# Head sums on TensorE in two pieces of eight values in place of four of four, with a new order of all stages

**Profiler page.** How to read it: one execution, slowest core, us unless ns; L and a number is a source line. 1 busy time by engine, 2 the same in 40 slices (tenths; PEclk the granted TensorE clock), 3 DMA queues, 4 the chain that set the end, 5 groups by cost and what they waited for, 6 DMA issues and landing times.

```text
span 1650.1 us, 28458 instructions
## 1 busy us (share of the span) xinstructions
PE 1595.5 (97%) x9762; PEld 1244.4 (75%) x9762; DVE 1502.5 (91%) x2359; ACT 1059.5 (64%) x2121; POOL 1358.2 (82%) x722
## 2 busy tenths in 40 slices
PE   5879999999999999999999999999999999999977
PEld 5757777877777787777778777777877777887756
DVE  5489999999999999999999999999999999999991
ACT  3347666776766677666667676666767666676543
POOL 4578888988888898888889888888988888898751
PEclk8989999999999999999999999999999999999999
DMA  8344565554456555445545544555544465554440
GB/s 272 72 79 78 114 133 119 114 115 100 102 116 133 115 118 109 99 102 124 132 112 123 102 100 105 127 126 111 128 97 99 106 131 121 113 125 100 86 86 26
DMA packets 169453, 184.51 MB, mean 112 GB/s; under 512 B 19424, under 2 KB 154208, under 8 KB 169184
## 3 DMA queue, kind: packets, MB, share of 16 engines
q1 hardware_dynamic: 155488, 144.95, 43.5%
q0 software_dynamic: 5120, 20.98, 4.7%
q10 hardware_dynamic: 8704, 16.78, 2.8%
HBM read 29.53 MB, written 16.78 MB: 28 GB/s over the span
## 4 chain that ended last, share of the span: by engine, by line
PE 83%; POOL 5%; ACT 3%; DMA 3%; DVE 3%; SPq 2%; issue 2%; POOLq 0%; DVEq 0%; ACTq 0%
PE W L893 32%; PE W L1068 14%; PE W L1083 7%; PE O L1050 7%; PE R L893 5%; PE W L971 4%; PE W L987 4%; PE W L900 3%; POOL kv L424 2%; SPq L353 2%; DMA vB<-vT 2%; PE W L1092 2%; PE W L1038 1%; PE W L1030 1%; DMA wv_s<-in_wv 1%
## 5 line engine op out<-in xcount | busy, mean ns | idle before, releaser
L835 DVE TENSOR_TENSOR_SCAN state<-DK,state,kv 128x256 f32<-128x256 f32 x1024 | 688.7, 729 | 21.7 <-POOL kv L424 20.0
L424 POOL TENSOR_TENSOR kv<-vB,kT 128x1024 f32<-128x1024 f32 x256 | 604.6, 2369 | 25.8 <-DMA vB<-vT 18.0
L413 POOL TENSOR_TENSOR mx<-mx,xT 128x1024 f32<-128x1024 f32 x160 | 350.6, 2191 | 153.4 <-DVE mx L807 153.0
L845 DVE TENSOR_TENSOR state<-state,R 128x1024 f32<-128x1024 f32 x256 | 303.7, 1207 | 21.5 <-PE R L893 20.5
L1068 PE MATMUL W<-wo_s,yT 128*128 128x512 f32 x512 | 233.4, 599 | 0.7 <-POOL yT L446 0.7
L893 PE MATMUL W<-mx,wg_s 128*128 128x256 f32 x1024 | 231.6, 379 | 0.0
L893 PE MATMUL W<-mx,wv_s 128*128 128x256 f32 x1024 | 226.3, 379 | 0.1
L807 DVE TENSOR_TENSOR mx<-W,delta 128x512 f32<-128x512 f32 x320 | 209.6, 680 | 14.9 <-PE W L971 14.9
L893 PEld LDWEIGHTS W<-mx,wg_s 128*128 128x128 f32 x1024 | 194.7, 190 | 26.5
L893 PEld LDWEIGHTS W<-mx,wv_s 128*128 128x128 f32 x1024 | 192.2, 190 | 25.1 <-issue 0.3
L1068 PEld LDWEIGHTS W<-wo_s,yT 128*128 128x128 f32 x512 | 95.5, 196 | 99.3 <-issue 98.4
(11 more groups left out here) (115 smaller groups left out, 2955.4 us busy)
## 6 DMA issues: line engine op xcount, KB each, us to landing
vB<-vT SPq DMA_DIRECT2D x1024, 128.0 KB, 3.3
out_h<-h ACTq DMA_DIRECT2D x32, 512.0 KB, 5.1
zs<-zs SPq DMA_DIRECT2D x32, 64.0 KB, 1.9
state<-in_wx SPq DMA_DIRECT2D x1, 1280.0 KB, 7.9
h<-in_tok,idx_u POOLq DMA_INDIRECT x64, 5.8
wv_s<-in_wv SPq DMA_DIRECT2D x1, 1024.0 KB, 16.2
state<-in_w_ffn_t SPq DMA_DIRECT2D x1, 1024.0 KB, 18.7
state<-in_w_ffn SPq DMA_DIRECT2D x1, 1024.0 KB, 21.0
```

What stands on the lines that cost most here:

```text
L413: nc.gpsimd.tensor_tensor(m, m, xT[:, n.off % 2, :, 1:TB + 1], ALU.add).then_inc(p_add, 1)
L424: nc.gpsimd.tensor_tensor(kv[:, at:at + 2, :, :], vB[:, slot:slot + 2, :, :], kT[:, j.off % 2:j.off % 2 + 1, :, :].to_broadcast([P, 2, HH, ...
L835: ins = nc.vector.tensor_tensor_scan(state[:, v, hh, 1:TB + 1], d_t[:, hh, :], kv[:, v % KVRING, hh, :], state[:, v, hh, 0:1], ALU.mult, A ...
L845: nc.vector.tensor_tensor(s, s, R[:, :].rearrange("p (m a t) -> p m a t", m=1, a=HH).to_broadcast([P, 2, HH, TB]), ALU.mult)\
```

**Starting point.**

| what | value |
|---|---|
| time, median of 3 runs | 1652.31 us (1651.59 to 1653.04) |
| the profiled execution's time | 1652.09 us |
| its span | 1650.1 us |
| TensorE matmul busy | 1595.5 us (97%) |
| VectorE busy | 1502.5 us (91%) |
| GpSimd busy | 1358.2 us (82%) |
| ScalarE busy | 1059.5 us (64%) |
| chain that ended last | TensorE 83%, GpSimd 5%, ScalarE, DMA and VectorE 3% each |

**Reference program.**

```python
h = W[x] + A[x] @ B                                   # token rows and a low-rank part
# attention with a recurrent state, on _layernorm(h)
def step(S, inp):
    rt, kt, vt, dt = inp
    kv = kt[..., :, None] * vt[..., None, :]
    ot = jnp.einsum('bhk,bhkv->bhv', rt, S + bonus[None, :, :, None] * kv)
    return (S * dt[..., :, None] + kv, ot)
_, o = jax.lax.scan(step, S0, (r_t, k_t, v_t, decay))
on = (o - mean) * jax.lax.rsqrt(var + EPS) * gn_w + gn_b
h = h + (on * (gh * sigmoid(gh))) @ Wo
h = h + ffn(_layernorm(h))                            # binarised weight, bias
```

**Change tried.** The diff without the list:

```diff
@@ -571,7 +571,7 @@
                 if j.off % PER_SEQ == 0:
                     return
                 act.wait_ge(v_scan, j.times(HV, VG * (m + 1) - HV))
-                act.wait_ge(pe_red, j.times(VT, m + 1 - VT))
+                act.wait_ge(pe_red, j.times(2, m // 2 - 1))
                 nc.scalar.activation(state[:, VG * m:VG * m + VG, :, 0:1], state[:, VG * m:VG * m + VG, :, TB:TB + 1], ACT.Copy).then_inc(a_c, 1)
 
             def x_turned(n, i):
@@ -820,7 +820,7 @@
                 if v % VG == 0:
                     if j.off % PER_SEQ == 0:
 
-                        wait(dve, pe_red, j.times(VT, v // VG + 1 - VT))
+                        wait(dve, pe_red, j.times(2, v // (2 * VG) - 1))
                         nc.vector.memset(state[:, v:v + VG, :, 0:1], 0.0).then_inc(v_c, 1)
                         dve.wait_ge(v_c, VT * (j.off // PER_SEQ) + v // VG + 1)
                     else:
@@ -859,7 +859,7 @@
             def sum_o(j, i):
 
                 dve.wait_ge(p_bv, j.times(1, 1))
-                dve.wait_ge(pe_red, j.times(VT, 2 * i + 2))
+                dve.wait_ge(pe_red, j.times(2, i + 1))
                 o = ob[:, j.off % 2, 2 * i:2 * i + 2, :]
                 nc.vector.tensor_tensor(o, o, O[i][:, :].rearrange("p (m t) -> p m t", m=2), ALU.add).then_inc(v_ob, 1)
 
@@ -1039,17 +1039,16 @@
                                            start=(hh == 0), stop=(hh == HH - 1))
                 ins.then_inc(f, 1)
 
-            def reduce_heads(j, m):
-
-                if m % 2 == 0:
-
-                    wait(pe, v_ob, j.times(2, m // 2 - 1))
-                pe.wait_ge(v_p, j.times(PAIRS, VG // 2 * (m + 1)))
-                for hh in range(HH):
-                    for vi in range(VG):
-                        ins = nc.tensor.matmul(O[m // 2][NH * vi:NH * vi + NH, (m % 2) * TB:(m % 2) * TB + TB],
-                                               head_sel[:, hh, 0, :], state[:, VG * m + vi, hh, 0:TB],
-                                               start=(hh == 0), stop=(hh == HH - 1), tile_position=(0, NH * vi))
+            def reduce_heads(j, i):
+
+                wait(pe, v_ob, j.times(2, i - 1))
+                pe.wait_ge(v_p, j.times(PAIRS, VG * (i + 1)))
+                for m in (2 * i, 2 * i + 1):
+                    for hh in range(HH):
+                        for vi in range(VG):
+                            ins = nc.tensor.matmul(O[i][NH * vi:NH * vi + NH, (m % 2) * TB:(m % 2) * TB + TB],
+                                                   head_sel[:, hh, 0, :], state[:, VG * m + vi, hh, 0:TB],
+                                                   start=(hh == 0), stop=(hh == HH - 1), tile_position=(0, NH * vi))
                 ins.then_inc(pe_red, 1)
 
             def variance(t, _):
```

More of the change, by code:

```diff
@@ L45 @@
 SCHEDULE = [
[L46 to L74, removed]
+    ("dv_scan", 6, -39), ("pe_yT", 0, -15), ("act_v", 0, -47), ("gp_kv", 1, -55), ("dv_lora", 0, -37),
@@ new lines @@
+    ("sp_spread", 1, -22), ("pe_yT", 1, -15), ("act_yT", 0, -49), ("dv_lora", 1, -37), ("dv_prod", 1, -39),
+    ("pe_red", 0, -14), ("act_yT", 1, -49), ("gp_sq", 0, -56), ("dv_scan", 7, -39), ("sp_spread", 2, -22),
+    ("dv_h2", 0, -40), ("pe_ffn", 0, -15), ("act_v", 1, -47), ("dv_zg", 0, -38), ("gp_kv", 2, -55), ("pe_ffn", 1, -15),
+    ("act_mx0", 0, -46), ("dv_mus", 4, -38), ("sp_spread", 3, -22), ("dv_mus", 5, -38), ("pe_z", 0, -12), ("act_f", 0, -49),
+    ("gp_gather", 0, -53), ("dv_scan", 8, -39), ("pe_fT", 0, -15), ("act_d", 0, -47), ("dv_scan", 9, -39),
@@ new lines @@
+    ("sp_spread", 4, -22), ("dv_h2", 1, -40), ("pe_fT", 1, -15), ("act_c", 0, -47), ("gp_add", 0, -54), ("dv_prod", 2, -39),
+    ("dv_prod", 3, -39), ("sp_spread", 5, -22), ("pe_red", 1, -14), ("act_f", 1, -49), ("dv_mus", 6, -38),
+    ("gp_kv", 3, -55), ("pe_zr", 0, -12), ("act_c", 1, -47), ("dv_scan", 10, -39), ("dv_scan", 11, -39),
+    ("sp_spread", 6, -22), ("pe_pg", 0, -13), ("act_z", 0, -46), ("gp_gate", 0, -56), ("dv_mus", 7, -38),
+    ("pe_var", 0, -14), ("act_store", 0, -49), ("dv_scan", 12, -39), ("dv_mus", 8, -38), ("sp_spread", 7, -22),
@@ new lines @@
+    ("pe_pg", 1, -13), ("act_sq", 0, -48), ("gp_kv", 4, -55), ("dv_mus", 9, -38), ("dv_prod", 4, -39), ("pe_mus", 0, -12),
+    ("act_th", 0, -47), ("dv_scan", 13, -39), ("sp_spread", 8, -22), ("gp_add", 1, -54), ("pe_proj", 4, -13),
+    ("act_c", 2, -47), ("dv_yl", 0, -40), ("dv_yl", 1, -40), ("pe_zr", 1, -12), ("act_zr", 0, -46), ("dv_scan", 14, -39),
+    ("gp_add", 2, -54), ("sp_spread", 9, -22), ("pe_proj", 0, -12), ("act_rg", 0, -48), ("dv_scan", 15, -39),
+    ("dv_prod", 5, -39), ("pe_mus", 1, -12), ("act_th", 1, -47), ("gp_kv", 5, -55), ("dv_prod", 6, -39),
@@ new lines @@
+    ("sp_spread", 10, -22), ("pe_bs", 0, -13), ("act_y", 0, -48), ("dv_prod", 7, -39), ("dv_out", 0, -40),
+    ("gp_kv", 6, -55), ("pe_agT", 0, -11), ("act_c", 3, -47), ("dv_zl", 0, -37), ("sp_spread", 11, -22), ("dv_out", 1, -40),
+    ("pe_w2", 0, -12), ("act_zr", 1, -46), ("dv_ob", 0, -39), ("gp_bonus", 0, -55), ("pe_lora", 0, -11), ("act_t2", 0, -46),
+    ("dv_ob", 1, -39), ("sp_spread", 12, -22), ("dv_scan", 0, -38), ("pe_wo", 0, -14), ("act_agT", 0, -45),
+    ("gp_kv", 7, -55), ("dv_scan", 1, -38), ("pe_mus", 2, -12), ("act_bs", 0, -47), ("dv_scan", 2, -38), ("sp_zg", 0, -21),
@@ new lines @@
+    ("dv_gate", 0, -38), ("gp_delta", 0, -53), ("pe_wo", 1, -14), ("act_ew", 0, -46), ("dv_scan", 3, -38),
+    ("dv_scan", 4, -38), ("sp_spread", 13, -22), ("pe_proj", 1, -12), ("act_s1", 0, -45), ("dv_mus", 0, -37),
+    ("gp_add", 3, -54), ("pe_xT", 0, -11), ("act_n1", 0, -45), ("dv_mus", 1, -37), ("dv_on", 0, -39),
+    ("sp_spread", 14, -22), ("pe_xT", 1, -11), ("act_k", 0, -46), ("gp_mix0", 0, -53), ("dv_gate", 1, -38),
+    ("pe_mus", 3, -12), ("act_xT", 0, -45), ("dv_scan", 5, -38), ("dv_ruk", 0, -38), ("sp_spread", 15, -22),
@@ L75 @@
+    ("gp_add", 4, -54), ("pe_pv", 0, -12), ("act_s2", 0, -48), ("dv_prod", 0, -38), ("dv_mus", 2, -37), ("pe_mus", 4, -12),
+    ("act_xT", 1, -45), ("dv_mus", 3, -37), ("sp_spread", 0, -21), ("gp_kv", 0, -54), ("pe_pv", 1, -12), ("act_n2", 0, -48),
+    ("dv_agl", 0, -36),
 ]
```

**Predicted.** The prediction took TensorE to bound the kernel almost everywhere; its only counted term, 0.13 us a block from paired head sums (4.2 us in 32 blocks), gave 1648 us, range 1639 to 1670 us.

**After the run.** New time over old: 1.0094, so slower.

The changed kernel takes 1668.03 us (median of 4 runs, 1667.35 to 1668.67) against 1652.67 us for the kernel before on the same chip. The ratio is 1.0094, with a 95% interval of 1.0079 to 1.0109. The profiled execution took 1668.67 us, its span is 1666.8 us.

The account below looks back on a forecast made before the run.

Parts of the forecast that it names:

- TensorE is full, so what is added to its stream moves the end: Long middle stretch: TensorE busy 599.50 of 600 us, so anything taken from or added to its stream moves the end.
- The head sums gain 0.13 us a block: Head sums on TensorE: two more groups now stand together, 2 x 1.00 - 1.87 = 0.13 us a block, 4.2 us in 32 blocks.
- the way to the other side: Variance matmul: strongest way to a slower kernel, a 4.0 us chain from the head sums with less TensorE work covering it.
- tie: Variance matmul with GpSimd free: 0.47 + 3.45 us of work against 4.0 us, 0.1 to 0.2 us a block eating the gain.
- pessimistic case: Variance matmul with GpSimd in mid-product: about 1.2 us more lost, 1.3 us for 31 blocks, ending at about 1688 us.
- I count nothing for filling and draining: Start and end of the run: TensorE pipeline depth stays at about 3.6 periods by the two lists, so no time counted.
- the prediction's sum: Whole kernel: the head-sum gain of 4.2 us in 32 blocks alone, giving 1648.1 us.

**Why the prediction was wrong.**

The forecast was 1648 us, 4 us faster; the kernel took 1668.03 us, 15.4 us slower.

- **Main cause.** The new order of the stages, not the fusing, costs the time: with the new order and the four pieces kept, the kernel took 1668.2 us against 1668.03 us for the change as a whole and 1652.7 us before. Its largest part is the variance matmul, which TensorE reaches just as the squares that it needs arrive: it takes 0.75 in place of 0.43 us a block. With GpSimd's first addition of squares cut short, so that the chain to the variance was 0.54 us shorter, it took 0.45 us and the kernel 1658.15 us. So 9.9 of the 15.4 us came back. This is somewhat more than the wait itself costs, since of the 8.1 us by which the profiled spans differ 1.7 us came from behind the last decay-rank projection, where the chain stands in series in the old order too.
- **"TensorE is full, so what is added to its stream moves the end": right.** A block of TensorE's stream grew from 48.33 to 48.78 us in mid-run, and the end moved with it.
- **The head sums gain 0.13 us a block: right in size.** They fell from 3.88 to 3.74 us. But the gain comes from two groups standing next to each other, not from one call: four calls in the same places show the same 1.87 us per pair.
- **The variance wait was named as the way to the other side, and its tie was mis-sized.** This is the step that failed. The prediction set 3.92 us of work on TensorE against a chain of 4.0 us from the head sums over the squares to the variance, called this a tie when GpSimd is free, priced it at 0.1 to 0.2 us a block, and let it only cancel the gain. Measured: a chain of 4.13 us against 4.13 us of work, since the spread behind the head sums takes 0.67 in place of 0.47 us, and still 0.32 us a block lost on average. What was missing is that a late semaphore also exposes the weight load, which otherwise runs under the matmuls ahead: 0.25 us a block even where the wait itself is nothing. Where GpSimd was in the middle of a product the stage took up to 1.08 us, but that was so in 9 of the first 30 blocks only, so the 1688 us of the pessimistic case was too much.
- **A second wait was not seen.** The first value projection takes 3.70 in place of 3.45 us in every block, about 7 us in the run; the prediction had no term for it. It looked at engine chains and not at the deal of the four banks, whose refill distance changes with every move in the list. The traces show the load following the emptied bank by 0.11 us, and with more time ahead of the projection (a swap on ScalarE) it took 3.45 us again. No run gave this time back in the total: the swap moved a larger wait, 0.85 us, onto the bank of k (1686.96 us), and with half of k left out on ScalarE the kernel took 1666.73 us, 1.3 us less, which is within the scatter of the executions.
- **"I count nothing for filling and draining": wrong for the drain.** By the two lists the depth of the pipeline stayed, but in the last block the order decides what stands in series. The part behind the last decay-rank projection is 4.4 us longer: all of the first half's sums and the back transposes now lie ahead of the second half's sums, and from the first sums to the last it takes 11.8 in place of 7.6 us (11.7 us with the new order and four pieces). This is read from the traces; no run tested it alone.
- **The rest nearly balances.** Standing behind the head sums costs the spread 0.21 us a block, where it used to cost the back transposes 0.15 us.
- **The range held by luck.** The 1668.03 us lie just below its upper end of 1670 us, but neither the prediction's sum nor its pessimistic case has the exposed weight load, the wait for the bank or the slower last block, which made up the time.
- **The price of fusing in the old order stays open.** Fused there, with the first group moved to the second's place, the kernel took 1678.81 us, mostly because the lone group had covered a wait of 0.76 us a block for turned rows and a bank. No run fused the groups and kept that cover.

**What to carry to other kernels.**

When an engine is full and a list sets its order, look for each wait at what the engine does between the producer's start and the wait, and ask for slack of a weight load (about 0.25 us here) beyond a tie. With a small ring of banks dealt out in list order, work out for each fill who empties its bank and what stands in between: a small stage that needs no bank is cover, and to merge it away can cost more than it saves (0.76 against 0.14 us a block). Compare stage by stage, since in 600 us of mid-run TensorE's busy share was 99.9% before and 99.8% after.

**What the runs showed of the hardware that was not expected.**

- A semaphore that arrives just as TensorE finishes its matmuls costs 0.25 us without any idle matmul time in the profile: 0.68 against 0.43 us at the variance, 3.70 against 3.45 us at the value projection.
- The stage behind matmuls that use part of the array's columns takes longer: four spread matmuls took 0.67 us behind the head sums and 0.47 us behind a projection; eight back transposes 1.02 and 0.87 us; four matmuls of a mix 0.67 us behind the decay-rank projection and 0.47 us elsewhere. Behind the head sums the spread's first weight load starts 0.07 us before their end (851.22 and 851.29 us), where the load behind the spread starts 0.28 us before its end (851.69 and 851.97 us). No run varies this by itself.
- In the last block the granted clock was 0.50 from 1613.2 to 1616.8 us, which is 1.2 of 2.4 GHz, after TensorE had no matmul from 1604 to 1611 us. The 32 head-sum matmuls there took 3.57 us; in mid-run, at 1.00, they take 1.87 us. Busy time by stretch of the changed kernel (stretch, length, PE, PEld, DVE, ACT, POOL; granted clock, DMA share, GB/s):

```profile
1604.00:1611.00 7.00, 0.00 (x0) 0.00 (x0) 7.00 (x11) 6.57 (x13) 5.97 (x3) 0.69 0.00 0
1613.20:1616.80 3.60, 3.60 (x34) 1.42 (x33) 3.50 (x6) 0.60 (x1) 0.00 (x0) 0.50 0.00 0
```
